# A perceiver layer on one core: first fold with high parts first, 13 extra transposes, values by turns of the batch, ten homes in the last batch, and weight sums in the loop

**Profile.** How to read it: one execution, slowest core, us unless ns; L and a number is a source line. 1 busy time by engine, 2 the same in 40 slices (tenths; PEclk the granted TensorE clock), 3 DMA queues, 4 the chain that set the end, 5 groups by cost and what they waited for, 6 DMA issues and landing times.

```text
span 837.4 us, 14076 instructions
## 1 busy us (share of the span) xinstructions
PE 791.5 (95%) x4350; PEld 631.9 (75%) x4354; DVE 603.3 (72%) x1008; ACT 578.6 (69%) x955; POOL 548.3 (65%) x390
## 2 busy tenths in 40 slices
PE   6999999999999999999999999999999988989975
PEld 5767788877887788778877887787878766866753
DVE  5446777777777767776767777777777995886674
ACT  3658687878786867677777877787777665545542
POOL 3478777868796879687969796878687672123120
PEclk9999999999999999999999999999999999999997
DMA  6332222222222223131313231314132320000000
GB/s 207 113 99 67 90 79 80 79 80 79 78 78 78 79 77 98 59 103 54 104 54 104 66 110 55 105 53 117 40 120 75 113 85 1 2 1 13 14 1 25
DMA packets 51247, 61.53 MB, mean 73 GB/s; under 512 B 6912, under 2 KB 37904, under 8 KB 51216
## 3 DMA queue, kind: packets, MB, share of 16 engines
q1 hardware_dynamic: 51216, 61.13, 24.4%
HBM read 60.07 MB, written 1.05 MB: 73 GB/s over the span
## 4 chain that ended last, share of the span: by engine, by line
PE 76%; DVE 8%; issue 6%; POOL 5%; ACT 3%; DMA 1%; POOLq 0%; DVEq 0%; ACTq 0%
PE low L1280 31%; PE high L1310 28%; PE low L1267 3%; PE high L1331 2%; POOL pt_lo L467 2%; PE low L1339 2%; PE low L1477 1%; POOL cn_lo L461 1%; PE low L1296 1%; DVE prob L1092 1%; POOL ct_lo L454 1%; PE high L1590 1%; PE high L1320 1%; DVE nmax_a L1089 1%; PE high L1339 1%
## 5 line engine op out<-in xcount | busy, mean ns | idle before, releaser
L467 POOL TENSOR_TENSOR pt_lo<-prob,pt_hi 128x512 fp32r<-128x512 f32 (+1 forms) x208 | 270.4, 1301 | 137.6 <-ACT pt_hi L617 137.0
L868 DVE TENSOR_TENSOR top<-low,top 128x512 f32<-128x512 f32 (+1 forms) x176 | 121.1, 688 | 118.6 <-ACT prob L605 116.8
L605 ACT ACTIVATE prob<-low 128x512 f32<-128x512 f32 x192 | 114.6, 597 | 129.5 <-PE low L1280 129.1
L1310 PE MATMUL high<-pt_hi,cn_hi 128*128 128x512 f32 (+1 forms) x416 | 167.4, 402 | 4.3 <-POOL pt_lo L467 4.3
L1310 PE MATMUL high<-pt_lo,cn_hi 128*128 128x512 f32 (+1 forms) x416 | 163.6, 393 | 0.0
L1310 PE MATMUL high<-pt_hi,cn_lo 128*128 128x512 f32 (+1 forms) x416 | 163.5, 393 | 0.0
L881 DVE TENSOR_TENSOR prob<-prob,low 128x512 f32<-128x512 f32 (+1 forms) x208 | 140.8, 677 | 1.6 <-PE low L1296 1.6
L617 ACT ACTIVATE pt_hi<-prob 128x512 fp32r<-128x512 f32 (+1 forms) x208 | 131.6, 633 | 13.6 <-PE high L1310 4.7
L1280 PE MATMUL low<-qp_hi,ct_hi 128*128 128x512 f32 (+1 forms) x416 | 134.3, 404 | 4.2 <-DVE qp_lo L907 3.4
L610 ACT ACTIVATE prob<-prob 128x512 f32<-128x512 f32 (+1 forms) x208 | 129.8, 624 | 10.7 <-DVE prob L881 10.5
L1280 PE MATMUL low<-qp_hi,ct_lo 128*128 128x512 f32 (+1 forms) x416 | 130.6, 395 | 0.0
(11 more groups left out here) (193 smaller groups left out, 975.7 us busy)
## 6 DMA issues: line engine op xcount, KB each, us to landing
raw_t<-in_ctx_t SPq DMA_DIRECT2D x48, 512.0 KB, 3.7
raw_n<-in_ctx_nat SPq DMA_DIRECT2D x48, 512.0 KB, 3.8
raw_t<-in_ctx_t SPq DMA_DIRECT2D x16, 65.0 KB, 2.0
raw_n<-in_ctx_nat SPq DMA_DIRECT2D x16, 65.0 KB
prob<-in_w_gate SPq DMA_DIRECT2D x1, 1024.0 KB, 4.8
prob<-in_w_up SPq DMA_DIRECT2D x1, 1024.0 KB, 4.8
prob<-in_w_down SPq DMA_DIRECT2D x1, 1024.0 KB, 5.5
out<-xs SPq DMA_DIRECT2D x8, 128.0 KB, 1.7
```

What stands on the lines that cost most here:

```text
L467: pool.tensor_tensor(pt_lo[0:n, at, :], prob[0:n, par, t, :], pt_hi[0:n, at, :].bitcast(F32), ALU.subtract).then_inc(pt_lo_ok, 1)
L605: act.activation(prob[0:n, par, u, :], from_[0:n, :], ACT.Copy).then_inc(raw_ok, 1)
L868: dve.tensor_tensor(top[0:n, :], from_[0:n, :], prob[0:n, par, 0, :] if u == 1 else top[0:n, :], ALU.max).then_inc(bank_free, 1)
L1310: last = pe.matmul(acc_ps[2 * par + k][:, :], c_n[0:n, t, k * P:(k + 1) * P], p_t[0:n, h, :], start=(t == 0 and i == 0), stop=(t == NT - 1 ...
```

**Starting point.**

| what | before |
| --- | --- |
| time, median of 3 runs (lowest to highest) | 835.85 us (834.3 to 835.92) |
| time of the profiled execution, and its span | 839.4 us, 837.4 us |
| busy: TensorE, VectorE, ScalarE, GpSimd | 791.5 (95%), 603.3 (72%), 578.6 (69%), 548.3 us (65%) |
| TensorE waits for pt_lo (GpSimd, line 467) | 4.3 us in 4 waits, longest 1.8 us |
| TensorE waits for row_top (VectorE, line 874) | 3.4 us in 7 waits, longest 2.1 us |
| reductions of weights (VectorE, line 998) | 6 of 1.21 us each, from 657.2 to 685.6 us |
| granted clock of TensorE from 662.6 to 666.4 us | 0.56 (12 matmuls) |
| wk_lo done, first ct_lo done (GpSimd, lines 505 and 454) | 10.27 us, 13.84 us |

**Task.**

```python
def _L0_xattn_ref(x, context, Wq, Wk, Wv, Wo, bo):      # 8 heads of 64; context of 1601 rows
    scores = jnp.einsum('bhnd,bhmd->bhnm', q, k) * scale
    attn = jax.nn.softmax(scores, axis=-1)
    out = jnp.einsum('bhnm,bhmd->bhnd', attn, v)
    ...
    return out @ Wo + bo
...
def weight_quant(w):
    scale = 1.0 / jnp.clip(jnp.mean(jnp.abs(w)), EPS, None)
    q = jnp.clip(jnp.round(w * scale), -1.0, 1.0) / scale
...
x = x + _L0_xattn_ref(_layernorm(x, axis=-1), ctx_1024, ...)   # x is 16 x 64 x 256
x = x + _L0_attn_ref(_layernorm(x, axis=-1), ...)              # causal, 16 heads of 16
x = x + _L0_ffn_ref(_layernorm(x, axis=-1), ...)               # three matrices, each through weight_quant
```

**Modification.** The first fold and the first scores tile multiply high by high first and wait for the low parts only where these are read. TensorE transposes the identity 13 times, before its first transpose of data, into a bank that nobody reads. In all scores tiles the product with the low part of the context stands second and that with the low part of the queries third. `values` goes over the two batches inside, over the eight groups of heads outside. The last batch has ten homes for its probabilities: four of the usual ones and six in the buffers of the context (`ct_hi`, `ct_lo`), which it reads no more; `split_acc` and `invert` of its predecessor stand at tile 6 instead of 3. The feed-forward weights come as one array of six halves, a half is loaded and reduced in each of six pairs inside the loop, and the scales are computed at tile 3 of the last batch. The weights themselves are loaded where they were.

```diff
@@ -114,6 +114,7 @@
         up8 = sb("up8", [P, KD * F], BF16)
         w_q8 = [heads[:, :, 0:PW].bitcast(BF16), up8[:, :].rearrange("p (n c) -> p n c", n=NJ),
                 heads[:, :, PW:2 * PW].bitcast(BF16)]
+        w_part = up8[:, :].bitcast(F32)
         bias_qkv = sb("bias_qkv", [P, 3, KD])
         bias_q = sb("bias_q", [P, KD])
...
@@ -331,6 +333,23 @@
         def home(par, t):
             i = NT * par + t
             return i % 3 if i < 2 * NT - 8 else (i - (2 * NT - 8)) % 4
+
+        ct_home = [[c[:, :, :].rearrange("p k m -> p (k m)")[:, i * NQ:(i + 1) * NQ] for i in range(6)] for c in (ct_hi, ct_lo)]
+
+        def ends(b):
+            return isinstance(b, int) and b == NB - 1
+
+        def in_context(t):
+            return 1 <= t <= 6 or t >= 10
+
+        def parts(b, par, t):
+            if not ends(b):
+                return pt_hi[:, home(par, t), :], pt_lo[:, home(par, t), :]
+            if in_context(t):
+                i = t - 1 if t <= 6 else t - 10
+                return ct_home[0][i], ct_home[1][i]
+            i = 3 if t == 0 else t - 7
+            return pt_hi[:, i, :], pt_lo[:, i, :]
 
         @block.sync
         def _(sp):
...
@@ -400,22 +419,22 @@
                 load_t(1, c)
             for m, name in enumerate(("aBq", "aBk", "aBv")):
                 sp.dma_start(bias_qkv[:, m, :], a[name]).then_inc(ld_b, 16)
-            with sp.Fori(0, NB // 2 - 1) as i:
-                for par in (0, 1):
-                    batch(i * 2 + par, True, True)
+            batch(0, True, True)
+            batch(1, True, True)
+            with sp.Fori(0, PAIRS - 2) as i:
+                sp.wait_ge(wabs_ok, i + 1)
+                sp.dma_start(w_part, a["w_ffn"][i, :, :]).then_inc(ld_part, 16)
+                batch(i * 2 + 2, True, True)
+                batch(i * 2 + 3, True, True)
             def load_square(n, *pairs):
                 for to, name in pairs:
                     sp.dma_start(to, a[name].rearrange("(k p) n -> p k n", p=P)).then_inc(ld_sq[n], 16)
 
-            def load_ffn(n, name):
-                k = a[name].shape[0] // P
-                sp.dma_start(w_raw[n].rearrange("p (k n) -> p k n", k=k),
...
+                sp.dma_start(w_raw[n].rearrange("p (h c) -> p h c", h=2),
+                             a["w_ffn"][2 * n:2 * n + 2, :, :].rearrange("h p c -> p h c")).then_inc(ld_f[n], 16)
 
             sp.wait_ge(t_lo_ok, NB * NC - 1)
...
             def split_p(b, par, t):
                 n = cols(t)
                 act.wait_ge(exp_ok, b * NT + (t + 1))
-                if not (starts(b) and t < 3):
+                if ends(b):
+                    if 1 <= t <= 6:
+                        act.wait_ge(score_ok, NB * NT)
+                    elif t == 0:
+                        act.wait_ge(pv_ok, b * NT - 2)
+                    else:
+                        act.wait_ge(pv_ok, b * NT if t <= 9 else b * NT + (t - 8))
+                elif not (starts(b) and t < 3):
                     act.wait_ge(pv_ok, b * NT + (t - 2))
-                act.activation(pt_hi[0:n, home(par, t), :], prob[0:n, par, t, :], ACT.Copy).then_inc(pt_hi_ok, 1)
+                act.activation(parts(b, par, t)[0][0:n, :], prob[0:n, par, t, :], ACT.Copy).then_inc(pt_hi_ok, 1)
 
             def split_qp(pair, k, h, from_):
                 act.wait_ge(qp_ok, pair * NF + (2 * k + h + 1))
...
@@ -660,8 +687,8 @@
                     elif more_n:
                         exps(b + 1, 1 - par, t + 2 - NT)
                         split_p(b + 1, 1 - par, t + 2 - NT)
-                    if t in (0, 3) and not starts(b):
...
@@ -982,31 +1008,25 @@
                     for kind, x, y, i in pieces(par, t, more, last):
                         if kind == "fold":
                             split_qp(pair + 1, x, y, bank(i)).then_inc(bank_free, 1)
-                    if t == 3 and not starts(b):
+                    if t == (3 if more_n else 6) and not starts(b):
                         split_acc(b - 1, 1 - par, 1)
                     if t == 0 and not starts(b):
                         split_sum(b - 1, 1 - par)
-                    if t == 3 and not starts(b):
+                    if t == (3 if more_n else 6) and not starts(b):
                         invert(b - 1, 1 - par, acc_ps[2 - 2 * par])
                     if t < NT - 1:
                         add_p(b, par, t + 1)
                     if par == 0 and t in (5, 6) and not starts(b):
                         take_heads(pair - 1, t - 5, loop_pair[t - 5])
-                    if last and NT * par + t in W_SUM_AT:
-                        n, half = W_SUM_AT[NT * par + t]
-                        dve.wait_ge(ld_f[n], 16)
-                        dve.tensor_reduce(w_abs[:, n, half:half + 1], w_raw[n][:, half * F:(half + 1) * F], AX.X,
-                                          ALU.add, apply_absolute_value=True).then_inc(wabs_ok, 1)
-                    if last and par == 0 and t == 4:
+                    if isinstance(b, int) and b == 1 and t == 4:
+                        dve.memset(w_abs[:, :], 0.0).then_inc(wabs_ok, 1)
                         key_masks()
+                    if par == 1 and t == 7 and not isinstance(pair, int):
+                        dve.wait_ge(ld_part, pair * 16)
+                        dve.tensor_reduce(w_abs[:, bass.ds(pair - 1, 1)], w_part, AX.X, ALU.add,
+                                          apply_absolute_value=True).then_inc(wabs_ok, 1)
                     if not more_n:
-                        if t == 8:
-                            dve.wait_ge(bo_ok, 1)
-                            add_cross(0, y_in_loop)
-                            statistics(0, "1", 0, x_a)
-                        if t == 10:
-                            normalise_rows(0, "1", 0, x_a, xn_a)
...
@@ -1257,6 +1283,23 @@
 
         @block.tensor
         def _(pe):
+            def fold_first(k, banks):
+
+                for i, (w, q) in enumerate(((wk_hi, qs_hi), (wk_lo, qs_hi), (wk_hi, qs_lo))):
+                    if k == 0 and i == 0:
+                        pe.wait_ge(qs_hi_ok, 1)
+                    if k == 0 and i == 1:
+                        pe.wait_ge(wk_lo_ok, 1)
+                    if k == 0 and i == 2:
+                        pe.wait_ge(qs_ok, 1)
+                    for j in range(NJ):
+                        for h in range(2):
+                            rows = slice(h * DH, (h + 1) * DH)
+                            last = pe.matmul(banks[h][:, j * P:(j + 1) * P], w[rows, j, k * P:(k + 1) * P], q[rows, j, :],
+                                             start=(j == 0 and i == 0), stop=(i == 2), skip_group_check=True)
+                            if j == NJ - 1 and i == 2:
+                                last.then_inc(qp_ok, 1)
+
             def fold_q(pair, k, banks):
 
                 pe.wait_ge(qs_ok, pair + 1)
...
@@ -1274,8 +1317,10 @@
                 n = cols(u)
                 if u % 4 == 0:
                     pe.wait_ge(t_lo_ok, b * NC + (u // 4 + 1))
-                parts = ((ct_hi, qp_hi), (ct_hi, qp_lo), (ct_lo, qp_hi))
+                parts = ((ct_hi, qp_hi), (ct_lo, qp_hi), (ct_hi, qp_lo))
                 for i, (c_t, q) in enumerate(parts):
+                    if starts(b) and u == 0 and i == 2:
+                        pe.wait_ge(qp_lo_ok, NF)
                     for k in range(KD):
                         last = pe.matmul(o[0:n, :], c_t[:, k, u * P:u * P + n], q[:, par, k, :],
...
@@ -1391,16 +1437,21 @@
                         pe.wait_ge(q_out, 2 * NJ)
                     if not first:
                         pv(b, par, t)
+                    if not more_n and t == 1:
+                        pe.wait_ge(bank_free, used(pair, 9))
+                        pe.wait_ge(wabs_ok, PAIRS - 1)
+                        pe.wait_ge(masks_ok, 3)
+                        pe.matmul(score_ps[0][:, 0:6], ones[:, :], w_abs[:, :], start=True, stop=True
+                                  ).then_inc(wsum_ok, 1)
                     if not more_n and t == 7:
+                        pe.wait_ge(wtotal_ok, 1)
                         cross_out(0, y_in_loop)
                     if not more_n and t == 11:
                         turn_x(0, x_first)
-                        pe.wait_ge(wabs_ok, 6)
-                        pe.wait_ge(masks_ok, 3)
-                        pe.matmul(score_ps[0][:, 0:6], ones[:, :], w_abs[:, :, :], start=True, stop=True
-                                  ).then_inc(wsum_ok, 1)
 
             pe.wait_ge(ident_ok, 2)
+            for _ in range(13):
+                pe.transpose(ps[7][:, 0:P], ident[:, :], ident[:, :])
 
             def turn_row(r, free):
...
@@ -1431,13 +1482,12 @@
 
             turn_row(0, None)
             project_first()
-            pe.wait_ge(wk_lo_ok, 1)
-            fold_q(0, 0, acc_ps[0:2])
-            fold_q(0, 1, acc_ps[2:4])
+            fold_first(0, acc_ps[0:2])
+            fold_first(1, acc_ps[2:4])
             turn_row(1, None)
```

(82 more changed lines are left out.)

**After the run.** Run time went up by 0.55%.

The changed kernel takes 840.42 us (median of 5 runs, 839.56 to 843.54) against 835.85 us: the ratio is 1.0055, with a 95% interval of 1.0031 to 1.0078. So it is slower by about 4.6 us, where 825 us had been forecast. The profiled execution of before (839.4 us) is one of its longest and that of the changed kernel (839.56 us) its shortest, which is why the two spans, 837.4 and 837.5 us, are the same while the medians differ; the traces are therefore compared stretch by stretch. Where the median execution of before saves 3.5 us against the traced one, no trace shows.

What follows compares the result with a forecast made beforehand. TensorE, busy 95% of the span, was taken as the bound, so only its idle stretches and slow matmuls could give time: 835.85 - 3.5 - 5.5 - 3 + 1 = 824.85 us, predicted as 825 us, range 819 to 831.

Steps and rivals of the forecast that it cites:

- the tail: Feed-forward values steps: alternating batches lets one column half's weights load beside the other's matmul; 1 us for three steps, 3 us.
- Loop: Six pairs inside the loop: six reductions of 1.2 us and six loads of 512 KB move in, charged 1 us.
- The way to the other side: Loop reduction before row_max makes TensorE wait 1.2 us, then half clock 1.7 us, in six pairs: 849 us; slower 0.03.
- Start: First projection, fold and scores: 13 transposes raise TensorE's pace early, high parts first cut the fold's wait; 3.5 us saved.
- Last batches: End of cross-attention: reductions leave VectorE, shrinking the row_top wait; ten homes let copies run ahead of pv; 5.5 us saved.

**Why the prediction was wrong.**

The main cause of the slowdown is a step that the prediction's sum did not contain at all. The change moves `key_masks`, five small instructions of VectorE, from the last pair into batch 1. There they run beside GpSimd's subtractions, each of the slow ones ends within 0.05 us of one of those, and VectorE is held for 4.2 us; TensorE waits 3.61 us and then runs 5.2 us at the lower clock (granted 0.50). Between the same two marks batch 1 takes 48.57 us instead of 42.28, +6.29 us. With `key_masks` alone moved back the kernel took 834.85 us (ratio to before 0.9978), and with it left in place but its two products issued as tensor_tensor 834.1 us (0.9975), against 840.42 us (1.0055). The prediction passed over that line of the diff, which stands under the memset of the weight sums, and priced only the sums. The second cause is the tail, which was to save 3 us and lost time; it is the second point below.

Point by point:

- **Loop: six reductions and six loads cost 1 us.** The size held: six pairs took 1.24 us more. But the reductions are not what costs it: the half of a pair that contains one took 42.37 us against 42.34 in the mean, the other half 39.85 against 39.67. The load of 512 KB falls in that other half; whether it or the new order of the products costs the 0.18 us is not shown. The way to the other side that the prediction named, a late VectorE that makes TensorE wait and drop to the lower clock, was the right mechanism at the wrong instruction: it happened once, in `key_masks`, and not in the six reductions.
- **Tail: values by turns of the batch save 1 us in each of three steps, 3 us.** This step failed. `values` did become 1 us shorter (2.24 us to the next instruction, not 3.23), but in the first three steps VectorE, busy with other work, scaled its result almost as late (in the second step 747.50 us against 747.15 for the first half, 748.13 against 748.07 for the second), so the saved time became idle time of TensorE; the waits for the scaled outputs rose from 1.5 to 3.4 us, and in most steps the lower clock followed. A step of the feed-forward part took 29.86 us in the old order, 29.56 us in the new one where the clock stayed up, and 31.2 us where it fell. The stretch up to the third step grew by 3.51 us. Only in the last step, where VectorE does wait for `values`, did the forecast 1 us come through: the transposes of the scaled result start 3.15 us after `values`, not 4.11, and to the end the changed kernel takes 43.90 us, not 46.87. In these two traces the tail thus loses only 0.5 us; the loss that the medians show is larger, and no trace shows where all of it lies. With the old order alone put back the kernel took 836.09 us (0.9993 of before); with the new order and 12 idle transposes per step in the two waits behind `values`, 832.94 us (0.9964), at a granted clock of 1.00. The second of these runs shows that the lower clock is what the new order loses by. With `key_masks` moved back and the old order together, one step of the feed-forward part ran at the lower clock all the same (31.57 us), so the old order makes it rarer and does not rule it out.
- **Start: 3.5 us.** The size held in the traced execution, in part by luck: the second row_top (the reduction to each row's largest score, once per batch) comes 3.67 us earlier, but only 1.0 to 3.2 us earlier in the other five traces with this start. The reason held in part: the fold and the first scores ran at the higher pace, the projection (3.75 us) did not. In three other traces the projection did (2.02 us), and the clock then fell again in the fold, which waited for the low part of the key weights. Without the 13 transposes the fold was slow and the second row_top came at 85.92 us, 0.6 us before the old start, but no difference in the time of the kernel could be measured.
- **Last batches: 5.5 us.** The mechanism held, the size was 4.23 us (1.13 and 3.10) up to the first key projection. That projection, which before ran at a granted clock of 0.50, kept 1.00, which is worth 1.35 us more (92.61 us for the stretch behind it, against 91.26 in the changed kernel with the old order of `values`). The wait for row_top fell from 2.07 to 0.78 us with no lower clock behind it, and the waits of pv from 4.3 to 3.4 us; GpSimd, as forecast, is still what they wait for.

With `key_masks` moved back and the old order of `values` the remaining three parts gave 830.4 us, 0.81% or 6.8 us under before, and the stretches above give about as much: 3.67 + 4.23 - 1.24 = 6.7 us, 8.0 with the key projection. The start alone varies by more than that difference from one execution to the next, so the agreement is rough. The prediction's terms for these come to 3.5 + 5.5 - 1 = 8 us. What went wrong is what was left out, and the tail.

On the hold of VectorE by GpSimd the Trainium skill, SBUF — State Buffer, section Who interferes with whom, says that copies, casts and tensor_scalar can block each other with GpSimd on a shared pair of SBUF ports for a whole instruction, and tensor_tensor with two SBUF inputs too where GpSimd reads. This case agrees: a cast, two tensor_scalar and one of two tensor_tensor which take 0.15 to 0.22 us where nothing holds them, ended within 0.05 us of GpSimd's instruction beside them and took up to 2.21 us. The loop fits this: the one tensor_tensor of 128x512 that reads both inputs from SBUF takes 0.96 to 1.10 us and ends 0.56 us behind a subtraction of GpSimd in all 14 cases, while those that read one input from PSUM take 0.67 to 0.69 us beside GpSimd.

**What to carry to other kernels.**

When small instructions move to another stage, look at what the other engines do there: five instructions that cost TensorE no wait over 0.3 us in the last pair cost 6.3 us beside a subtraction of GpSimd of 2.17 us. A shorter stage of TensorE gains nothing when the next wait ends on another engine, and it can lose, because the idle time that it leaves can bring the lower clock; before shortening it, read from the chain what releases the instruction behind it. If a short wait cannot be removed, idle transposes into a bank that is no longer read can keep the clock up; here six in each of two waits per step brought the changed kernel to 832.94 us.

**What the runs showed of the hardware that had not been expected.**

- A wait of 3.61 us before 117.80 us was followed by 5.2 us at a granted clock of 0.50; a wait of 1.55 us at the same place left it at 1.00. Around the transposes of the scaled outputs two waits of about 0.9 us close to each other were followed by the lower clock in 6 of 8 steps of the feed-forward part and not in the other two (31.2 and 29.6 us per step); one such wait with one of 0.2 us before it, in 1 of 6.
- Transposes of the identity in those waits kept the granted clock at 1.00 in all the steps. The Trainium skill, TensorE: Matmul & The Clock Gate, Part 4 on the transpose, says that matmuls in transpose mode do not count as a busy array in the same way. Here the transposes were enough; the trace lists them as matmuls, 0.11 us apart, and does not show whether they run in that mode, so page and measurement need not contradict each other.
- Matmuls of 64 columns of weights and 34 moving columns, taken in turns of the two column halves, follow each other 30 ns apart per instruction (32 from 715.56 to 716.52 us), and 52 ns apart (32 in 1.65 us) when one half is finished before the other.
